# A decoder layer on one core: split parts repeated by transfers within SBUF, norm products ahead of v, stores in pieces, and a second queue for half of the first stack's loads

**Trace summary.** How to read it: one execution, slowest core, us unless ns; L and a number is a source line. 1 busy time by engine, 2 the same in 40 slices (tenths; PEclk the granted TensorE clock), 3 DMA queues, 4 the chain that set the end, 5 groups by cost and what they waited for, 6 DMA issues and landing times.

```text
span 279.7 us, 4807 instructions
## 1 busy us (share of the span) xinstructions
PE 214.0 (76%) x1568; PEld 172.1 (62%) x1568; DVE 208.5 (75%) x509; ACT 167.1 (60%) x313; POOL 119.4 (43%) x152
## 2 busy tenths in 40 slices
PE   0694424789898887798799606998999399999995
PEld 0352213578687665685567505556898387888985
DVE  5867989999989999966665796743387983756554
ACT  3499899999989998853354112335456236722220
POOL 5331355677555776708346003002176707462200
PEclk9999855655757777555589655599999979999999
DMA  5407668894303287000001200000000000010001
GB/s 140 118 0 179 154 171 230 218 293 98 83 5 79 54 254 224 2 1 2 1 0 35 117 0 1 0 2 0 0 0 2 0 1 4 1 37 0 2 0 40
DMA packets 35865, 17.85 MB, mean 64 GB/s; under 512 B 18680, under 2 KB 33536, under 8 KB 35584
## 3 DMA queue, kind: packets, MB, share of 16 engines
q1 hardware_dynamic: 35840, 17.54, 23.7%
HBM read 12.56 MB, written 4.98 MB: 63 GB/s over the span
## 4 chain that ended last, share of the span: by engine, by line
PE 53%; DVE 25%; issue 9%; ACT 5%; DMA 3%; POOL 3%; SPq 1%; DVEq 0%; ACTq 0%; POOLq 0%
PE P L1190 36%; PE PO L1190 12%; PE PM L1190 4%; DVE dist_mem L958 3%; DVE dist L1012 3%; POOL m_gt L569 2%; DVE xn L889 1%; DMA k_split<-split_mem 1%; DMA x_sb<-x 1%; DMA stn<-n_split 1%; DVE dist_mem L1154 1%; DVE dist_mem L977 1%; ACT sqn L732 1%; DVE split_mem L869 1%; DVE dist_mem L951 1%
## 5 line engine op out<-in xcount | busy, mean ns | idle before, releaser
L813 ACT ACTIVATE dist_mem<-P,gub 128x512 f32<-128x512 f32 x32 | 21.9, 688 | 37.8 <-PE P L1190 37.8
L1154 DVE SCALAR_TENSOR_TENSOR dist_mem<-P,gub,dist_mem 128x512 f32<-128x512 f32 x32 | 23.7, 750 | 22.0 <-ACT dist_mem L813 21.9
L569 POOL TENSOR_SCALAR m_gt<-dist_mem 128x768 uint8<-128x768 f32 x16 | 34.3, 2144 | 5.7 <-issue 3.8
L560 POOL TENSOR_TENSOR dist<-dist,cf 128x128 f32<-128x128 f32 x32 | 14.6, 455 | 43.8 <-DVE dist L1012 43.8
L1190 PE MATMUL P<-cf,dist 128*128 128x128 f32 x96 | 27.5, 372 | 7.2 <-ACT shift L749 7.2
L1190 PE MATMUL P<-xhi,whi 128*128 128x512 f32 x64 | 27.1, 424 | 6.1 <-DVE dist_mem L1154 5.6
L1190 PE MATMUL PO<-proj_mem,dist_mem 128*128 128x128 f32 x244 | 30.1, 276 | 0.0
L1190 PEld LDWEIGHTS PO<-proj_mem,dist_mem 128*128 128x128 f32 x244 | 29.3, 192 | 1.0
L1190 PEld LDWEIGHTS P<-cf,dist 128*128 128x128 f32 x96 | 18.2, 189 | 13.1 <-ACT shift L749 9.8
L1190 PE MATMUL P<-xhi,wlo 128*128 128x512 f32 x64 | 25.7, 402 | 0.0
L1190 PE MATMUL P<-xlo,whi 128*128 128x512 f32 x64 | 25.5, 398 | 0.0
(11 more groups left out here) (221 smaller groups left out, 552.6 us busy)
## 6 DMA issues: line engine op xcount, KB each, us to landing
q_split<-split_mem SPq DMA_DIRECT2D x16, 128.0 KB, 2.6
k_split<-split_mem SPq DMA_DIRECT2D x4, 512.0 KB, 3.6
stq<-q_split SPq DMA_DIRECT2D x16, 128.0 KB
stk<-k_split SPq DMA_DIRECT2D x16, 128.0 KB
split_mem<-no_rows SPq DMA_DIRECT2D x1, 1024.0 KB, 6.7
wgu<-gate_w SPq DMA_DIRECT2D x1, 1024.0 KB, 6.7
wgu<-up_w SPq DMA_DIRECT2D x1, 1024.0 KB, 9.9
dist<-no_rows SPq DMA_DIRECT2D x1, 1024.0 KB, 4.8
```

The costliest lines, as they stand in the source:

```text
L560: pool.tensor_tensor(wideq, wideq, cm, ALU.add)
L569: pool.tensor_scalar(m_gt[:, g.k % 2, :], e2[:, g.k % 2, :], 4.0 - ATT_EPS, None, ALU.is_gt).then_inc(sm["gt_done"], 1)
L813: A(sil[:, f, :], (P1, P2)[f][:, 0, :], ACT.Silu, bias=gub[:, 0, one:one + 1]).then_inc(sm["sil_done"], 1)
L1154: V.scalar_tensor_tensor(hT[:, z % 2 * 2 + f, :], (P1, P2)[f][:, 1, :], gub[:, 1, one:one + 1], sil[:, f, :], ALU.add, ALU.mult).then_inc( ...
```

**Timings so far.**

| | before |
|---|---|
| time, median of 3 (range) | 281.1 us (280.28 to 282.52) |
| the profiled execution: time, span | 281.64 us, 279.7 us |
| granted TensorE clock, mean of the span | 0.786 |
| busy PE / DVE / ACT / POOL | 214.0 / 208.5 / 167.1 / 119.4 us |
| chain of waits, share of the span | PE 53%, DVE 25%, issue 9%, ACT 5%, DMA 3%, POOL 3% |
| DMA, 16 engines | 35,865 packets, 17.85 MB, 23.7% |

**Computes.**

```python
q, k, v = (proj(Wq), proj(Wk), proj(Wv))      # layernorm(x) @ W.T, by head
qn = jnp.sum(q * q, axis=-1)
kn = jnp.sum(k * k, axis=-1)
qk = jnp.einsum('bhnd,bhmd->bhnm', q, k)
diff_sq = jnp.maximum(qn[..., :, None] - 2.0 * qk + kn[..., None, :], 0.0)
ed = jnp.sqrt(diff_sq + EPS)
ns = qn[..., :, None] + kn[..., None, :]
...
scores = -beta * dist                          # causal mask, softmax, @ v
```

**Patch.** A part that stands in several slots is written once by its engine, and SyncE repeats it into the other slots by a transfer within SBUF. The f32 copies qkf and the bf16 copies u0 and u1 are gone: VectorE reads P1 itself, and the upper halves of f32 values as bf16. The norm products stand ahead of the v products on TensorE. The first pair's stores go in pieces, each as its slots are ready, and queries go in one transfer of 128 partitions for what were four of 32. The key and norm loads of the first stack (k = 0) are issued by ScalarE, those of the second stack and all queries by SyncE.

```diff
@@ storage
-        q_dram = nc.dram_tensor("q_split", [NP, 4, SLOTS, DH, 4, PT_], bf16, kind="Internal").ap()
+        q_dram = nc.dram_tensor("q_split", [NP, SLOTS, 2, 2, DH, 4, PT_], bf16, kind="Internal").ap()
+        top_half = lambda t: t.bitcast(bf16).rearrange("p (s n two) -> p s n two", s=2, two=2)[:, :, :, 1]
@@ SyncE
+            def repeat(c, half, slots, of):
+                many = len(range(SLOTS)[slots])
+                sp.dma_start(split[c][:, half, slots, :],
+                             split[c][:, half, of, :].unsqueeze(1).broadcast_to([128, many, CT])).then_inc(sm["repeated"], 16)
+            def repeat_parts(c):
+                sp.wait_ge(sm["hi_done"], 2 * c + 1)
+                repeat(c, 0, slice(1, 3), 0)
+                sp.wait_ge(sm["hi_done"], 2 * c + 2)
+                repeat(c, 1, slice(3, 6, 2), 1)
+                sp.wait_ge(sm["split_c"], 2 * c + 1)
+                repeat(c, 0, slice(4, 5), 3)
+                sp.wait_ge(sm["split_c"], 2 * c + 2)
+                repeat(c, 1, slice(4, 5), 2)
-            store_q(0, sm["q0_stored"])
-            store_kn(0, sm["k0_stored"], sm["n0_stored"])
+            repeat_parts(0)
+            sp.wait_ge(sm["low_done"], 2)
+            store_slots(q_dram, 0, 0, slice(7, 8), sm["q0_stored"])
+            sp.wait_ge(sm["repeated"], 64)
+            store_slots(q_dram, 0, 0, slice(0, 6), sm["q0_stored"])
+            store_slots(k_dram, 0, 1, slice(0, 7), sm["k0_stored"])
+            sp.wait_ge(sm["qsplit_done"], 1)
+            store_slots(q_dram, 0, 0, slice(6, 7), sm["q0_stored"])
+            sp.wait_ge(sm["split_done"], 1)
+            store_slots(k_dram, 0, 1, slice(7, 8), sm["k0_stored"])
+            store_norms(0, sm["n0_stored"])
             sp.wait_ge(sm["zeroed"], 1)
-            for k in range(2):
-                load_stack(sp, 0, k, first=True)
-            store_q(1, stored[1])
-            store_kn(1, stored[1], stored[1])
-            sp.wait_ge(stored[1], 96)
+            sp.wait_ge(sm["q0_stored"], 48)
+            load_queries(sp, 0, 0)
+            load_queries(sp, 0, 1)
+            sp.wait_ge(sm["k0_stored"], 32)
+            load_keys(sp, 0, 1)
+            sp.wait_ge(sm["n0_stored"], 16)
+            load_norms(sp, 0, 1)
+            repeat_parts(1)
+            store_all(1)
+            sp.wait_ge(stored[1], 48)
@@ ScalarE
-                wait(act, "split_b", 2 * c)
                 for s in range(2):
-                    A(split[c][:, s, 0:3, :] if s == 0 else split[c][:, s, 1:6:2, :],
-                      P1[:, s, :].unsqueeze(1).broadcast_to([128, 3, CT]), ACT.Copy, scale=sign)
-                    A(qkf[:, s, :], P1[:, s, :], ACT.Copy, scale=sign).then_inc(sm["qkf_done"], 1)
+                    A(split[c][:, s, s, :], P1[:, s, :], ACT.Copy, scale=sign).then_inc(sm["hi_done"], 1)
                     A(qk_sq[:, s, :], P1[:, s, :], ACT.Square).then_inc(sm["sq_done"], 1)
...
                 for s in range(2):
-                    A(u0[:, s, :], P2[:, s, :], ACT.Identity, scale=coef[:, :], **bias)
                     A(wn[:, s, :], P2[:, s, :], ACT.Identity, scale=coef[:, :], **bias).then_inc(sm["wn_done"], 1)
+                if c == 1:
+                    act.wait_ge(sm["stack0"], 32)
+                    act.wait_ge(sm["k0_stored"], 32)
+                    load_keys(act, 0, 0)
+                    act.wait_ge(sm["n0_stored"], 16)
+                    load_norms(act, 0, 0)
@@ VectorE
-                    V.tensor_tensor(r1[:, s, :], qkf[:, s, :], first, ALU.subtract).then_inc(sm["split_b"], 1)
+                    V.scalar_tensor_tensor(r1[:, s, :], P1[:, s, :], (1.0, -2.0)[s], first, ALU.mult,
+                                           ALU.subtract).then_inc(sm["split_b"], 1)
-                    V.tensor_copy(mid, r1[:, s, :].unsqueeze(1).broadcast_to([128, 2, CT])).then_inc(sm["split_c"], 1)
+                    V.tensor_copy(mid, r1[:, s, :]).then_inc(sm["split_c"], 1)
-                    link(V.scalar_tensor_tensor(w1[:, s, :], u0[:, s, :], col(K_G1), wn[:, s, :], ALU.mult, ALU.add))
-                    link(V.tensor_copy(u1[:, s, :], w1[:, s, :]))
-                    dst = split[c][:, 0, 6, :] if s == 0 else ksl[:, :]
-                    last = V.scalar_tensor_tensor(dst, u1[:, s, :], col(K_G2), w1[:, s, :], ALU.mult, ALU.add)
+                    link(V.scalar_tensor_tensor(w1[:, s, :], wn_top[:, s, :], col(K_G1), wn[:, s, :], ALU.mult, ALU.add))
+                    link(V.scalar_tensor_tensor(w2[:, s, :], w1_top[:, s, :], col(K_G2), w1[:, s, :], ALU.mult, ALU.add))
                     if s == 0:
-                        last.then_inc(sm["qsplit_done"], 1)
+                        V.tensor_copy(split[c][:, 0, 6, :], w2_top[:, 0, :]).then_inc(sm["qsplit_done"], 1)
@@ TensorE
-                if c == 0:
-                    transpose_rows(NO[0, 1], PM)
+                wait(pe, "wn_done", 2 * c)
+                for s in range(2):
+                    pe.wait_ge(sm["sq_done"], 2 * c + s + 1)
+                    mm(P2[:, s, :], headblk, qk_sq[:, s, :]).then_inc(sm["nrm_full"], 1)
+                    if c == 0 and s == 0:
+                        transpose_rows(NO[0, 1], PM)
                 wait(pe, "v_done", c)
...
-                wait(pe, "wn_done", 2 * c)
-                for s in range(2):
-                    pe.wait_ge(sm["sq_done"], 2 * c + s + 1)
-                    mm(P2[:, s, :], headblk, qk_sq[:, s, :]).then_inc(sm["nrm_full"], 1)
```

More of the change, by code:

```diff
@@ L207, in decoder_layer @@
         proj_mem = sb("proj_mem", [128, 8 * CT])
-        qkf = over(proj_mem, [128, 2, CT])
+        top_half = lambda t: t.bitcast(bf16).rearrange("p (s n two) -> p s n two", s=2, two=2)[:, :, :, 1]
+        w2 = over(proj_mem, [128, 2, CT])
+        w2_top = top_half(proj_mem[:, 0:2 * CT])
+        wn_top = top_half(proj_mem[:, 4 * CT:6 * CT])
         qk_sq = over(proj_mem, [128, 2, CT], at=2 * CT)
@@ L213, in decoder_layer @@
         w1 = over(w1_mem, [128, 2, CT])
+        w1_top = top_half(w1_mem[:, :])
         wd = over(proj_mem, [128, E * FC, D])
-        u0 = sb("u0", [128, 2, CT], bf16)
-        u1 = sb("u1", [128, 2, CT], bf16)
         split_mem = sb("split_mem", [128, NCH * SLOTS * CT])
@@ L220, in decoder_layer @@
         ctxT = over(split_mem, [128, NT], at=2048)
-        ksl = sb("ksl", [128, CT], bf16)
         nsl = sb("nsl", [128, NCH, CT], bf16)
@@ L294, in decoder_layer @@
         names = ("cf_in par_in cb_in wqkv_in misc_in ctx_in exp_in stack0 out_done qsplit_done "
-                 "q0_stored k0_stored n0_stored mv0_done mv1_done mv2_done r0_done xn_done tr_full xT_done v_full nrm_full qkf_done "
+                 "q0_stored k0_stored n0_stored mv0_done mv1_done mv2_done r0_done xn_done tr_full xT_done v_full nrm_full hi_done repeated "
                  "sq_done v_done wn_done split_b split_c split_done low_done par_a coef_done init_done chain_a "
@@ L382, in wide, with load_queries, load_keys, load_norms @@
             return t.broadcast_to(list(shape))
[L384 to L390, removed]
+        half = [slice(j * HALF, (j + 1) * HALF) for j in range(2)]
+        def load_queries(dma, bp, k):
             for j in range(2):
[L392 to L395, removed]
+                q = q_dram[bass.ds(bp, 1), :, j, k].rearrange("a s d g (m t) -> (a s) d (g m) t", t=HALF)
+                dma.dma_start(sq_[k][half[j], :, j, :], q).then_inc(stack_in[k], 16)
+        def load_keys(dma, bp, k):
             for j in range(2):
-                sp.dma_start(sk_[k][half[j], :, :], k_dram[n, :, j, k].rearrange("a s d g t -> (a s) d (g t)")).then_inc(stack_in[k], 16)
-            if first:
-                sp.wait_ge(sm["n0_stored"], 16)
+                keys = k_dram[bass.ds(bp, 1), :, j, k].rearrange("a s d g t -> (a s) d (g t)")
+                dma.dma_start(sk_[k][half[j], :, :], keys).then_inc(stack_in[k], 16)
+        def load_norms(dma, bp, k):
             for j in range(2):
                 last = slice(j * HALF + HALF - DH, (j + 1) * HALF)
-                sp.dma_start(sn_[k][last, :, :], n_dram[n, j, k].rearrange("a d g t -> (a d) (g t)")).then_inc(stack_in[k], 16)
+                norms = n_dram[bass.ds(bp, 1), j, k].rearrange("a d g t -> (a d) (g t)")
+                dma.dma_start(sn_[k][last, :, :], norms).then_inc(stack_in[k], 16)
         def front_banks(c):
@@ L463, in _ @@
             sp.wait_ge(sm["stack0"], 32)
-            def store_q(n, done):
-                sp.wait_ge(sm["qsplit_done"], n // 2 + 1)
-                sp.wait_ge(sm["low_done"], n // 2 * 2 + 2)
[L468 to L472, removed]
@@ L474, in store_kn @@
-            def store_kn(n, k_done, n_done):
+            def repeat(c, half, slots, of):
[11 more added lines that the diff above has]
+                repeat(c, 1, slice(4, 5), 2)
@@ new lines, in store_slots, with store_norms @@
+            def store_slots(to, n, half, slots, done):
+                cols = slice(n % 2 * PT_, (n % 2 + 1) * PT_)
```

(59 more changed lines are left out.)

**Predicted.** The prediction took a chain of latencies before the attention loop as the bound: first scores at 31.2 instead of 32.6 us, a 1.4 us gain reaching the end nearly one to one, likeliest 279.6 us, range 277.2 to 282.2.

**Effect.** The edit cost 0.77% of the run time.

| | before | after |
|---|---|---|
| time, median of 42 runs (range) | 280.69 us (276.73 to 286.40) | 283.88 us (279.34 to 295.64) |
| ratio of after to before, 95% interval | | 1.0077 (1.0049 to 1.0105) |
| the profiled execution: time, span | 281.64, 279.7 us | 283.44, 281.6 us |
| granted TensorE clock, mean | 0.786 | 0.781 |
| busy PE / DVE / ACT / POOL | 214.0 / 208.5 / 167.1 / 119.4 us | 212.4 / 206.9 / 159.7 / 119.2 us |

What follows compares the result with a forecast made beforehand.

Steps and rivals of the forecast that it cites:

- The scores start at 31.2 instead of 32.6 us: Before the attention loop: ScalarE's key and norm loads issued by 28.1 us, 3.09 us to land, a gain of 1.4 us.
- with no transfer on it, so an earlier start should reach the end nearly one to one: Behind the first scores: waits run through TensorE, VectorE and GpSimd only, so the 1.4 us gain should nearly all survive.
- The second chunk's stores come no later than before: SyncE's stores of the second chunk: claimed not delayed, with transfers within SBUF landing under VectorE's work on w; no size given.
- 128-byte pieces: Second stack's loads, issued ahead of the first stack's keys: if they slow those keys, the 1.4 us gain falls near 0.
- The way to slower that was named: TensorE, 53% of the chain: mean clock 0.77 instead of 0.786 would cost about 3 us against 1.4 gained, giving 282.7 us.

**Why the prediction was wrong.**

The forecast was 279.6 us, 1.4 us faster, in a range of 277.2 to 282.2 us. Measured was 283.88 us (median of 42), a ratio of 1.0077 (1.0049 to 1.0105). The main cause: the change lays q out in HBM by slot, so that a query load keeps about half of the 16 transfer engines busy, and it fills SyncE's queue ahead of pair 1's store (the second of the four pairs of sequences). So the stacks that units 4 and 6 of the attention loop use first come late, and TensorE waits 2.89 and 3.91 us for them: 2.18 us ahead at the first scores, it is 3.20 us behind at unit 6. The new layout put alone into the kernel before made it 1.8% slower (287.04 us, ratio 1.0181, 1.0106 to 1.0257).

- "The scores start at 31.2 instead of 32.6 us": right in direction, too small. They start at 30.44 us. ScalarE entered its second chunk at 20.48 us, not 21.6, and began to issue its key loads at 23.82 us, not 25.9. Issuing keys and norms then took 3.07 us, not 2.24, and the scores came 3.52 us behind the end of it, where 3.09 was reckoned.
- Behind the first scores the chain of waits runs "with no transfer on it, so an earlier start should reach the end nearly one to one": this step failed. The old chain was free of transfers because the later stacks' loads were in time, and the slack was small. In the changed kernel the scores of units 4 and 6 came 2.45 and 3.05 us behind the end of their loads' issuing; by that, an estimate, the old loads (issued by 42.97 and 54.95 us) had landed 1.4 to 2.0 us ahead of unit 4 (47.43 us) and 0.2 to 0.8 us ahead of unit 6 (58.20 us), less than the 2.18 us won. And both sides moved: scores 2.18 us earlier, the end of the issuing of unit 4's loads from 42.97 to 45.94 us. SyncE's issuing and transfers together went from 4% to 14% of the chain of waits.
- "The second chunk's stores come no later than before": failed as well. The first of them, pair 2's, went from 43.08 to 46.05 us, and pair 1's store, ahead of them on the same queue, from 33.48 to 34.64 us. Its parts were ready at 21.3 us, but it stood behind the first two stacks' query loads, which took 6.36 us to issue where they took 2.94, and behind the second chunk's repeats, 2.66 us to issue. With the store put ahead of the repeats it started at 31.75 us and the wait before unit 4 shrank to 0.26 us, but that before unit 6 stayed at 2.93 us, and the time was 1.0137 (1.0067 to 1.0207) of before, from six runs.
- The query loads were taken as unchanged, with only their "128-byte pieces" as a risk. The pieces are indeed the same; the shape of the transfer is not. The outermost dimension went from 64 merged rows to 8 slots, the share of busy transfer engines in the loads from 0.93 to 0.56, and the issue of the two query loads of unit 4's stack from 1.28 to 3.06 us. The kernel before had the same picture in its key loads, over 8 slots: 0.48. With the old layout back for pairs 1 to 3 the share was 1.04, the issue 1.31 us and the ratio 1.0003 (0.9953 to 1.0052), against 1.0106 of the changed kernel beside it, though waits of 1.93 and 3.21 us were left. With it back for all pairs they were 1.92 and 2.68 us; only with the store ahead of the repeats as well were both gone, at a ratio of 0.9974 (0.9917 to 1.0031). So the layout and the queue's order each have a part.
- The way to slower that was named, a lower granted clock, was not the main one. Over all executions with a recorded clock the mean is 0.781 in the changed kernel (44) and 0.779 in the kernel before (46). The two traces show the clock pushing both ways: between 125 and 168 us the changed kernel had the higher one (0.71 against 0.66) and its lag shrank from 2.47 to 0.69 us; from 224 us on a stretch at 0.59 against 0.72 added 1.2 us. The named figure for this case, 282.7 us, lay outside the forecast's own range.

The rule that decides the engines of a transfer stands in the Trainium skill, page "DMA: Bandwidth & Descriptors", section "Why a DMA increments its semaphore by 16 and not by 1": the largest number up to 16 that divides the slowest dimension of both sides. For 64 rows that is 16 and for 8 slots 8; the shares of 0.93 and 0.56 agree with it. The section "Issuing engines are not separate DMA queues" of that page calls the time to initiate a transfer "usually small relative to the DMA itself". Here the rows differ: the second of two query loads took 2.36 us to issue, and the last norm load of the same stack 2.50 us to land; such issues, added up, are a large part of why the later stacks were late.

What stays open: how much of the start's gain reaches the end once the waits are gone. One execution of the kernel with both edits was 3.91 us ahead at 163 us and had lost it by 197 us, at a granted clock of 0.70 against 0.91 over 180 to 197 us; over 12 runs the difference from before is not told from none. A load of queries by slot over all 16 engines was not tried. That the new layout costs time is shown; that it does so by the number of engines, and not by something else about it, is argued from the shares. Whether the store's place alone gains anything is open: six runs say 1.0137, while their trace was 1.71 us ahead of before at 166 us. Why the key loads took longer to issue (3.22 us against 1.95) once the query loads ahead of them were fast was not followed either.

**What to carry to other kernels.**

When a change alters the layout of a tensor that is stored and loaded again, look at both access patterns: fewer transfers in the store can cost merged dimensions in the load, and a transfer of the same bytes and pieces then ran on half of the engines here. A queue that issues in program order has a schedule of its own: when its early part grows or the consumer's start moves forward, add up its issue times up to the next transfer that someone needs, and put a store whose data are ready ahead of work that can wait. "No transfer on the chain" is a statement about slack, not about cost: read how early the next buffers landed before taking a gain as one to one.

**What the runs showed of the hardware.**

- The time to issue a transfer is not fixed. In a quiet stretch (70 to 100 us) a pair of query loads over 64 rows took 1.27 or 1.28 us to issue (before), over 8 slots 1.72 to 1.97 us (changed). Unit 4's pair in the changed kernel took 3.06 us, nearly all in the second load (0.65, then 2.36 us), and a pair behind 2 MB of other transfers 3.46 us before and 7.68 us after (58.47 and 60.02 us). That an issue waits for earlier transfers to drain would fit, but is not shown. Key loads of one form took 1.24 to 4.18 us a pair, the long ones behind queries.
- Loads issued by ScalarE and SyncE at the same time, all over 8 slots, together kept 0.50 to 0.53 of the engines busy (25 to 27 us in the changed kernel): the second queue added no engines.
- The granted clock differs between executions of one kernel and moves its time by more than this change does. Twelve executions of the kernel with both edits took 275.15 us at a mean of 0.806 to 285.17 us at 0.757. Differences below 1% needed dozens of runs, and a single trace has to be compared event by event, not by its span.
